# Two narrow attentions: outputs divided once per batch by turned sums, and token roots taken as a power on GpSimd

## The chip, the cores and the metric

One Trainium2 chip, one of its cores. The time is the device time of one execution in microseconds (us). The engines named below are TensorE (PE, with PEld for its weight loads), VectorE (DVE), ScalarE (ACT), GpSimd (POOL) and SyncE (SP, which issues the DMAs). They run side by side and wait for one another through semaphores.

## The reference, cut to what matters

A model of four layers, each a cross-attention and a feed-forward part, over x of 8 batches x 128 tokens x 256 features. The change touches the cross-attentions of the second and the fourth layer:

```
x = x + tanh(g_xattn[l]) * xattn_l(layernorm(x), ctx_1024)
# layer 1: 16 heads of 16 dims, 112 keys, and a second attention ("dca") over 16 more keys
q = _ln(x @ Wq + bq, qn_w, qn_b);  k, k_dca likewise
ctx = softmax(q k^T / 4) v  +  softmax(q k_dca^T / 4) v_dca ;  out = ctx @ Wo + bo
# layer 3: 32 heads of 8 dims, 128 keys, queries and keys turned by an axial rope
out = softmax(q k^T / sqrt(8)) v @ Wout + bout
```

A softmax's weights are exp(s - max) divided by their sum; dividing each head's output by the sum gives the same.

## The kernel before, in words

The program is one list of instructions per engine, in the order of 16 stages (8 kinds of layer part, two halves of the batches each). Stages 4 and 5 are the first narrow attention (`s == 2`, called the first below), 12 and 13 the second (`s == 6`). Class `Narrow` is their table: a loop over slots `v`, and in every slot each engine does its share for units that started at different times. `slots` gives the unit that starts in `v`. In the second attention a batch has 4 units, here A, B, C, D, each of two groups of 4 heads (512 columns of scores). In the first it has 3: A and B, of two groups of 4 heads with 112 keys each, and C, the dca unit of 256 columns.

In slot `v` the engines do, in this order:

- PE: `scores` of unit v; `turn_weights` (transposes of the weights) of unit v-2; `values` (the product with v, gathered in bank 5) of unit v-3; then by the tables `x_at`, `finish_at`, `project_at` and `turn_at` transposes of the next stage's x, the output projection of a finished batch (`finish`, first[t]+U+3, U being the units of a batch), the projection of queries, and the turning of a batch's queries.
- DVE: `maximum` of unit v, first group; `inverse_sums` of unit v-1, which waits for its exponentials; `maximum`, second group; `copy_turned` of unit v-2; `narrow_residual`; and parts of the next layernorm (`rows`), of the queries (`tokens`) and so on.
- ACT: copies of turned weights of unit v-2 between the `exponentials` of unit v (four a group, each with its accumulated sum in `n_sum`); at `out_at` (slot of C of the next batch) the copy of bank 5 to `n_out`, which `finish` needs and after which bank 5 is free for the next batch's `values`.
- POOL: `row_rstd`; the normalisation of unit v's weights (line 1635), for which `turn_weights` waits; `spread_k` and `pad_v`, which lay out keys and values of the next batch; `add_bias`.

`tokens` prepares the queries of a pair of batches in the first attention: bias, squares, sums over 16, and 1/sqrt by an integer seed and three Newton steps on DVE, 12 small operations of 128x32.

Of the kernel before, what the change touches and what calls it, by code (L numbers as in the profile page):

```python
# [36 lines left out]
P = 128  # L37
# [31 lines left out]
class Narrow:  # L69


    def __init__(self, s):
# [16 lines left out]
        if s == 2:  # L89
            self.residual_at, self.spread_at, self.rstd_at, self.centre_at = 0, 1, 2, 2  # L90
            self.x_at = {3: (1, 0), 4: (1, 1), 25: (2, 0), 26: (2, 1)}
            self.project_at = {5: 2, 7: 3}
            self.token_at = {5: [(2, 0)], 6: [(2, 1)], 7: [(2, 2)], 8: [(2, 3), (3, 0)], 10: [(3, 1)], 11: [(3, 2)],
                             13: [(3, 3)]}
            self.turn_back_at = None
        else:
            self.residual_at, self.spread_at, self.rstd_at, self.centre_at = 1, 1, 2, 3
            self.x_at = {4: (1, 0), 5: (1, 1), 24: (2, 0), 25: (2, 1)}
            self.project_at = {6: 2, 8: 3}
            self.token_at = {6: [(2, 0)], 7: [(2, 1)], 8: [(3, 0)], 9: [(3, 1)]}  # L100
# [41 lines left out]
    def accumulating(self, v):  # L142

        return any(self.first[t] + OUT_LAG <= v < self.out_at(t) for t in range(B))

# [18 lines left out]
def build(nc, dram, out):  # L164
    with ExitStack() as ctx:
# [51 lines left out]
        n_sum = sb("n_sum", [P, 4, 16])  # L217
# [76 lines left out]
        n_out = X[:, 512:768]  # L294
        kbd, vpad = ring(H, 0, 2), ring(H, 1024, 2)
# [91 lines left out]
        n_var, n_rstd, n_bias = sem("n_var"), sem("n_rstd"), sem("n_bias")  # L387
        n_qread, n_y, n_res = sem("n_qread"), sem("n_y"), sem("n_res")
# [119 lines left out]
        def _(pe):  # L508
# [424 lines left out]
            def narrow(n, beside):  # L933
# [21 lines left out]
                def shared_free(v):  # L955

                    pe.wait_ge(n_qread, na.batch_base // 2 + 2 + sum(at < v for at in na.project_at))
                    for c in range(2):
# [48 lines left out]
                def turn_weights(f, step):  # L1007

                    g, k, gi = step
                    pe.wait_ge(n_pn, gi + 1)  # L1010
# [34 lines left out]

                pe.wait_ge(c_v, na.batch_base + B)
# [20 lines left out]
                for v in range(na.last + FINISH_LAG + 1):  # L1067
# [6 lines left out]
                    if v - TURN_LAG in na.slots:  # L1074
                        t, f, steps = na.slots[v - TURN_LAG]
                        for step in steps:
                            turn_weights(f, step)
                    if v - OUT_LAG in na.slots:
                        side_read(v)
                        values(*na.slots[v - OUT_LAG])  # L1080
                    if v in na.x_at:
# [39 lines left out]
        def _(act):  # L1121
# [258 lines left out]
            def narrow(n, beside):  # L1380
# [23 lines left out]
                def exponentials(v, f, j, step):  # L1404
# [3 lines left out]
                    p = np_ring[s][na.np_slot[gi]]  # L1408
                    act.wait_ge(n_nb, gi + 1)
                    if na.np_before[gi] is not None:  # L1410
                        act.wait_ge(n_ptm, na.np_before[gi] + 1)
                    if f == "dca":
                        nc.scalar.activation(p[:, 0:256], dca_diff, ACT.Exp).then_inc(n_ex, 1)
                        return
                    for u in range(4):
# [1142 lines left out]
```

## Time and profile before

| | |
|---|---|
| median of 3 runs | 1178.77 us (1177.69 to 1179.26) |
| the profiled execution | 1173.02 us, its span 1171.2 us |
| mean granted TensorE clock | 0.965 |
| loop of the first attention | from 479 to about 587 us |
| loop of the second attention | from 866 to about 997 us |

The profile is of one execution, 1173.02 us long; the span is from its first to its last instruction. Times in the rows below are from the span's start. A timeline row gives start, length, engine, line, operation, output <- inputs, and in brackets the idle time before it with the engine and line that ended it. The granted clock is a share of 2.4 GHz: 0.50 is the level of 1.2 GHz.

### The profile page before, as it was taken

To read this page: it belongs to the slowest core of one execution; us is meant where nothing else is said; L and a number is where in the kernel's file an instruction comes from. 1 tells how busy PE (TensorE), PEld (TensorE's weight loads), DVE (VectorE), ACT (ScalarE), POOL (GpSimd) and SP (SyncE) were. 2 spreads that over 40 slices of the span, in tenths; PEclk is the share of its full clock that TensorE was granted. 3 is DMA by queue.
4 is the path that set the end of the run, shared out by engine and by line. 5 is a ranking of instruction groups with operands and counts; after the bars stand their busy time and mean duration, and the time that the engine had idled before them with its cause. 6 is when DMAs were issued, how large, how long until landed. Compare 5 with 4: busy or idle time off the path is not lost.

```text
span 1171.2 us, 17909 instructions
## 1 busy us (share of the span) xinstructions
PE 1043.0 (89%) x6084; PEld 810.0 (69%) x6084; DVE 724.1 (62%) x1568; ACT 612.5 (52%) x1996; POOL 413.6 (35%) x440
## 2 busy tenths in 40 slices
PE   6888898999999899787778998998878988799998
PEld 2678775899787788554467987896545555567775
DVE  4688824775276641368766725735757777866645
ACT  5756645784222211377756614632447898654442
POOL 0555312652374300356623301210108787750000
PEclk9999999999999899899999999998978999899999
DMA  9111100001000000400041000000020000000000
GB/s 309 32 36 55 38 18 0 19 2 52 23 1 1 1 1 1 179 2 1 1 173 49 1 1 1 2 1 27 1 104 3 2 1 2 1 1 1 18 1 18
DMA packets 14153, 34.49 MB, mean 29 GB/s; under 512 B 4080, under 2 KB 7792, under 8 KB 13040
## 3 DMA queue, kind: packets, MB, share of 16 engines
q1 hardware_dynamic: 14064, 33.35, 8.2%
q8 instruction: 50, 0.82, 0.3%
q14 instruction: 39, 0.32, 0.1%
HBM read 32.30 MB, written 1.05 MB: 28 GB/s over the span
## 4 chain that ended last, share of the span: by engine, by line
PE 57%; DVE 23%; ACT 9%; POOL 5%; issue 4%; DMA 1%; DVEq 0%; SPq 0%; ACTq 0%; POOLq 0%
PE bank L572 10%; PE bank L759 7%; PE bank L856 6%; PE bank L824 4%; PE bank L792 4%; PE bank L598 3%; ACT S L1417 3%; PE bank L660 3%; PE bank L634 2%; ACT S L1225 2%; PE bank L524 2%; DVE R L1709 2%; DVE neg_max L1712 1%; PE bank L1003 1%; POOL q_rstd L1528 1%
## 5 line engine op out<-in xcount | busy, mean ns | idle before, releaser
L1417 ACT ACTIVATE S<-bank,n_max 128x128 f32<-128x128 f32 (+1 forms) x320 | 112.7, 406 | 20.3 <-DVE n_max L2293 20.1
L572 PE MATMUL bank<-A,H 128*128 128x256 f32 x512 | 114.1, 380 | 1.3 <-DVE q_var L1708 1.3
L1545 POOL TENSOR_TENSOR S<-S,row_sum 128x512 f32<-128x512 f32 x64 | 66.7, 1041 | 134.4 <-DVE row_sum L1705 129.0
L1635 POOL TENSOR_TENSOR S<-S,n_sum 128x512 f32<-128x512 f32 (+2 forms) x84 | 83.1, 1008 | 75.6 <-DVE n_sum L2303 74.9
L572 PEld LDWEIGHTS bank<-A,H 128*128 128x128 f32 x512 | 96.0, 190 | 15.6 <-DVE q_var L1708 1.4
L2293 DVE TENSOR_REDUCE n_max<-bank 128x4 f32<-128x512 f32 (+1 forms) x96 | 61.4, 642 | 35.5 <-PE bank L1003 34.6
L1225 ACT ACTIVATE S<-bank,neg_max,q_rstd 128x128 f32<-128x128 f32 x128 | 57.0, 458 | 48.0 <-DVE neg_max L1712 48.0
L1417 ACT ACTIVATION_READ_ACCUMULATOR S<-bank,n_max 128x1 f32 x320 | 78.8, 248 | 0.0
L1016 PEld LDWEIGHTS bank<-consts,S 128*128 128x128 f32 (+1 forms) x328 | 37.0, 146 | 54.1 <-POOL S L1635 42.3
L1276 ACT ACTIVATE S<-bank 128x512 f32<-128x512 f32 x32 | 19.1, 598 | 98.6 <-PE bank L759 98.6
L1016 PE MATMUL bank<-consts,S 128*128 128x128 f32 (+1 forms) x328 | 51.7, 296 | 19.1 <-POOL S L1635 12.8
L1225 ACT ACTIVATE S<-bank,neg_max 128x128 f32<-128x128 f32 x128 | 45.3, 366 | 44.8 <-DVE neg_max L1709 44.8
L660 PE MATMUL bank<-S,ctx_tok 128*128 128x128 f32 x512 | 68.4, 277 | 0.0
L1705 DVE TENSOR_TENSOR S<-bank,S 128x512 f32<-128x512 f32 x32 | 22.1, 692 | 71.4 <-PE bank L759 70.1
L660 PEld LDWEIGHTS bank<-S,ctx_tok 128*128 128x128 f32 x512 | 63.4, 194 | 0.2
L1929 DVE COPY H<-bank 128x512 f32<-128x512 f32 x64 | 44.0, 687 | 31.6 <-PE bank L660 30.9
L792 PE MATMUL bank<-Bw,S 128*128 128x256 f32 x256 | 61.9, 387 | 0.0
L1528 POOL TENSOR_TENSOR q_rstd<-q_var,minus_half 128x4 f32<-128x4 f32 x32 | 32.2, 1007 | 80.8 <-DVE q_var L1708 80.8
L1003 PE MATMUL bank<-H,X 32*128 32x512 f32 (+1 forms) x192 | 57.5, 681 | 0.1
L1705 DVE TENSOR_TENSOR S<-bank,H 128x512 f32<-128x512 f32 (+1 forms) x48 | 33.2, 691 | 38.8 <-PE bank L838 34.1
L792 PEld LDWEIGHTS bank<-Bw,S 128*128 128x128 f32 x256 | 49.1, 194 | 8.4 <-issue 1.4
L1202 ACT ACTIVATE S<-bank 128x512 f32<-128x512 f32 x64 | 38.7, 604 | 30.0 <-PE bank L598 30.0
(332 smaller groups left out, 2866.0 us busy)
## 6 DMA issues: line engine op xcount, KB each, us to landing
Bw<-in_L_wo SPq DMA_DIRECT2D x2, 2048.0 KB, 12.1
Bw<-in_moe_w SPq DMA_DIRECT2D x1, 3072.0 KB, 13.5
A<-in_moe_w SPq DMA_DIRECT2D x1, 2992.0 KB, 10.7
A<-in_L_wq SPq DMA_DIRECT2D x1, 2048.0 KB, 12.7
Bw<-in_L_wqT SPq DMA_DIRECT2D x1, 2048.0 KB, 8.0
x_sb<-in_x SPq DMA_DIRECT2D x2, 512.0 KB, 8.7
A<-in_L_wk SPq DMA_DIRECT2D x1, 1024.0 KB, 8.3
Bw<-in_L_wvT SPq DMA_DIRECT2D x1, 1024.0 KB, 5.6
```

The source lines that it names most:

```text
L572: mm = nc.tensor.matmul(bank[6 + b // 2][:, (b % 2) * D:(b % 2 + 1) * D], heads[:, h, b * P:(b + 1) * P], out_w[s][:, h, :], start=(h == 0 ...
L660: mm = nc.tensor.matmul(bank[5 + 2 * (h % 2)][:, b * P:(b + 1) * P], ctx_tok[:, CB * c + b, :], pt_ring[h % 2][:, b * P:(b + 1) * P], star ...
L759: mm = nc.tensor.matmul(bank[2 * which + i % each][:, :], weights[:, f, :], x[:, f, :], start=(f == 0 and q == 0), stop=(f == 1 and q == 2))
L792: mm = nc.tensor.matmul(bank[6 + b // 2][:, (b % 2) * D:(b % 2 + 1) * D], gated[m % 4][0:w, b * P:(b + 1) * P], ff0_down[0:w, m, :], start ...
L856: mm = nc.tensor.matmul(bank[6 + f][:, :], weights, h, start=(m == 0 and q == 0), stop=(m == size - 1 and q == 2))
L1003: mm = nc.tensor.matmul(dst[:, 0:w], nqT[bt % 2][rows, f * P:(f + 1) * P], kbd[f][rows, 0:w], start=True, stop=True)
L1016: mm = nc.tensor.transpose(bank[na.pt_bank[gi]][0:w, u * P:(u + 1) * P], np_ring[s][na.np_slot[gi]][:, u * w:(u + 1) * w], ident)
L1225: e = nc.scalar.activation(p_ring[h % 4][:, cols], bank[2 + h % 2][:, cols], ACT.Exp, bias=neg_max[:, h, b:b + 1], scale=q_rstd[:, h, b:b ...
L1417: e = nc.scalar.activation(p[:, cols], bank[na.s_bank[gi]][:, cols], ACT.Exp, bias=n_max[:, slot, 4 * j + u:4 * j + u + 1], accum_out=n_su ...
L1545: nc.gpsimd.tensor_tensor(v, v, broadcast(row_sum[:, h, :], [P, CB, P]), ALU.mult)\
L1635: nc.gpsimd.tensor_tensor(p, p, broadcast(total, [P, m, w]), ALU.mult).then_inc(n_pn, 1)
L2293: nc.vector.tensor_reduce(top, sc, AX, ALU.max, negate=True).then_inc(n_nb, 1)
```

## The change

The weights are no longer normalised in the two attentions (but for the dca unit). The exponentials' sums of a whole batch gather in `n_sum` (`[P, 2, 32]`). Once per batch DVE takes the reciprocal of the sums, written out 256 wide (each head's sum repeated over its 16 or 8 dims), PE turns it into bank 7 (`spread_scales`), ACT copies that to `spread_sums`, and DVE multiplies bank 5 by it into `n_out` (`scale_output`), in place of ACT's copy. `turn_weights` waits for the exponentials alone. The dca weights are divided by their own sum and multiplied by the main sum, so that one scale serves both. In the first attention the token roots go to POOL: squares, a power of -1/2 over 128x32, and the multiplication; DVE keeps the sums. The tables of some slots move.

```diff
@@ Narrow tables
-            self.residual_at, self.spread_at, self.rstd_at, self.centre_at = 0, 1, 2, 2
-            self.x_at = {3: (1, 0), 4: (1, 1), 25: (2, 0), 26: (2, 1)}
-            self.project_at = {5: 2, 7: 3}
+            self.residual_at, self.spread_at, self.rstd_at, self.centre_at = 0, 0, 1, 1
+            self.x_at = {2: (1, 0), 3: (1, 1), 25: (2, 0), 28: (2, 1)}
+            self.project_at = {4: 2, 7: 3}
+            self.root_at = {6: 2, 9: 3}
...
-            self.project_at = {6: 2, 8: 3}
+            self.project_at = {8: 2, 9: 3}
@@ tensor
+                def spread_scales(t):
+                    pe.wait_ge(n_rs, na.batch_base + t + 1)
+                    for f in range(2):
+                        mm = nc.tensor.matmul(bank[7][:, D + f * P:D + (f + 1) * P], inverse_sums[:, f * P:(f + 1) * P], ident,
+                                              start=True, stop=True)
+                    mm.then_inc(n_scale, 1)
@@ scalar, at out_at
-                            act.wait_ge(n_otm, na.group_base + (t + 1) * na.n)
...
-                            nc.scalar.activation(n_out, bank[5][:, 0:D], ACT.Copy).then_inc(n_otc, 1)
+                            act.wait_ge(n_scale, na.batch_base + t + 1)
...
+                            nc.scalar.activation(spread_sums, bank[7][:, D:2 * D], ACT.Copy).then_inc(n_scaled, 1)
@@ gpsimd
+                def token_roots(a):
+                    pool.wait_ge(t_var, a + 1)
...
+                    nc.gpsimd.tensor_tensor(root, q_ss[:, 0, :], minus_half.broadcast_to([P, 32]), ALU.pow)\
...
+                    nc.gpsimd.tensor_tensor(q, q, broadcast(root, [P, 32, 16]), ALU.mult).then_inc(n_tok, 1)
...
-                            nc.gpsimd.tensor_tensor(p, p, broadcast(total, [P, m, w]), ALU.mult).then_inc(n_pn, 1)
@@ vector
+                def invert_sums(v, t, f, steps):
+                    if v != na.first[t] + na.units_each - 1:
+                        return
...
+                    nc.vector.reciprocal(inverse_sums.rearrange("p (h d) -> p h d", d=na.hd),
+                                         total.unsqueeze(2).broadcast_to([P, D // na.hd, na.hd])).then_inc(n_rs, 1)
+                def scale_output(t):
+                    dve.wait_ge(n_otm, na.group_base + (t + 1) * na.n)
+                    dve.wait_ge(n_scaled, na.batch_base + t + 1)
...
+                    tt(n_out, bank[5][:, 0:D], spread_sums, ALU.mult).then_inc(n_otc, 1)
```

The lists of instructions show where this lands. First DVE in the second attention, in the middle of its loop, from unit C of one batch to unit A of the next. Before (n_max is the maximum of a group, H the copy of turned weights, x_sb the residual, xn rows of the next layernorm):

```order
L2293 TENSOR_REDUCE n_max<-bank1 128x4
L2303 RECIPROCAL n_sum<-n_sum 128x8
L2293 TENSOR_REDUCE n_max<-bank3 128x4
L2312 COPY H<-bank4 128x512
L1708 TENSOR_SCALAR xn<-x_sb,mv,x_rstd 128x256 x2
L2293 TENSOR_REDUCE n_max<-bank0 128x4
L2303 RECIPROCAL n_sum<-n_sum 128x8
L2293 TENSOR_REDUCE n_max<-bank2 128x4
```

Now, the same place (X is `n_out`, bank5 the gathered output, the 128x256 H `inverse_sums`):

```order
L2337 TENSOR_REDUCE n_max<-bank3 128x4
L2376 COPY H<-bank4 128x512
L1760 TENSOR_TENSOR X<-bank5,H 128x256
L1763 TENSOR_SCALAR xn<-x_sb,mv,x_rstd 128x256 x2
L2337 TENSOR_REDUCE n_max<-bank0 128x4
L2337 TENSOR_REDUCE n_max<-bank2 128x4
L2376 COPY H<-bank4 128x512
L2376 COPY H<-bank6 128x512
L2337 TENSOR_REDUCE n_max<-bank1 128x4
L2356 RECIPROCAL H<-n_sum 128x256
L2337 TENSOR_REDUCE n_max<-bank3 128x4
```

The small reciprocal of every unit is gone; the multiplication by the scales stands ahead of unit D's maxima, and the wide reciprocal between the two maxima of the next A.

ACT around the same unit C, before and now (in turn: unit C's exponentials, the copy of bank 5 or of bank 7, and unit D's exponentials):

```order
L1417 ACTIVATE S,n_sum<-bank3,n_max 128x128 x4
L1451 ACTIVATE X<-bank5 128x256
L1417 ACTIVATE S,n_sum<-bank0,n_max 128x128 x4
L1417 ACTIVATE S,n_sum<-bank2,n_max 128x128 x4
L1401 ACTIVATE H<-bank6 128x512
```

```order
L1449 ACTIVATE S,n_sum<-bank3,n_max 128x128 x4
L1481 ACTIVATE H<-bank7 128x256
L1449 ACTIVATE S,n_sum<-bank0,n_max 128x128 x4
L1449 ACTIVATE S,n_sum<-bank2,n_max 128x128 x4
L1429 ACTIVATE H<-bank6 128x512
```

The place in ACT's list is the same; what it copies is another bank.

POOL in the first attention around slot 6, now (H<-A 128x448 is `spread_k`, COPY H<-A is `pad_v`, q_ss the token roots, n_sum the dca weights):

```order
L1687 TENSOR_TENSOR R<-R,n_sum 128x256
L1594 COPY H<-A 128x2x4x16
L1653 TENSOR_TENSOR q_ss<-q_ss,minus_half 128x32
L1657 TENSOR_TENSOR xn<-xn,q_ss 128x512
L1603 TENSOR_TENSOR H<-A,consts 128x448
L1645 TENSOR_TENSOR S<-xn 128x512
```

The power of 128x32 and its multiplication stand ahead of the `spread_k` that slot 9's scores need.

## Rows read from the trace of the kernel before

**Rows 1.** Groups of instructions by form, POOL: busy us, mean ns, idle before.

```profile
L1635 POOL TENSOR_TENSOR S<-S,n_sum 128x512 f32<-128x512 f32 x64 | 65.4, 1042 | 54.3 <-DVE n_sum L2303 53.6
...
L1670 POOL TENSOR_TENSOR trig<-trig,minus_half 128x32 f32<-128x32 f32 x4 | 21.7, 5414 | 14.9 <-DVE trig L1708 14.9
```

**Rows 2.** Busy time by stretch, the two starts and a batch of the second attention.

```profile
479.00:498.00 19.00, 10.93 (x56) 6.29 (x56) 9.29 (x26) 8.72 (x43) 10.39 (x11) 0.75 0.70 276
866.00:891.00 25.00, 18.51 (x84) 9.67 (x82) 16.13 (x33) 14.40 (x69) 11.63 (x11) 0.57 0.32 124
950.00:964.00 14.00, 12.98 (x126) 7.47 (x128) 11.97 (x27) 13.27 (x69) 11.71 (x15) 1.00 0.00 1
```

**Rows 3.** Timeline of ACT, second attention, one batch to the next.

```profile
945.61 0.55 ACT L1451 ACTIVATE X<-bank 128x256 f32<-128x256 f32 x1
945.88 0.54 ACT L1417 ACTIVATE S<-bank,n_max 128x128 f32<-128x128 f32 x1
949.80 0.60 ACT L1401 ACTIVATE H<-bank 128x512 f32<-128x512 f32 x1 [0.84 <-PE bank L1016]
...
959.49 0.42 ACT L1451 ACTIVATE X<-bank 128x256 f32<-128x256 f32 x1
```

**Rows 4.** Timeline of PE, the same batch.

```profile
946.41 0.64 PE L1039 MATMUL bank<-H 128*32 128x128 f32 x16 [1.01 <-ACT X L1451]
...
948.04 1.13 PE L1003 MATMUL bank<-H,X 32*128 32x512 f32 x4
949.10 1.09 PE L1016 MATMUL bank<-consts,S 128*128 128x128 f32 x8
```

**Rows 5.** Timeline of DVE, the same batch.

```profile
949.20 0.69 DVE L2293 TENSOR_REDUCE n_max<-bank 128x4 f32<-128x512 f32 x1 [1.33 <-PE bank L1003]
951.07 0.48 DVE L1712 SCALAR_TENSOR_TENSOR x_sb<-bank,tg,x_sb 128x256 f32<-128x256 f32 x1
957.87 1.51 DVE L1708 TENSOR_SCALAR xn<-x_sb,mv,x_rstd 128x256 f32<-128x256 f32 x2
```

**Rows 6.** Waits in the second attention: us in total, times, longest.

```profile
PE bank L1016 <- POOL S L1635: 4.5, 8, 2.5
DVE xn L1705 <- PE bank L737: 3.8, 2, 2.3
```

**Rows 7.** Groups by form, DVE: reciprocals, and another small operation.

```profile
L2303 DVE RECIPROCAL n_sum<-n_sum 128x8 f32<-128x8 f32 x48 | 9.4, 196 | 8.6 <-ACT S L1417 6.7 <-ACT R L1417 1.7
L2303 DVE RECIPROCAL n_sum<-n_sum 128x16 f32<-128x16 f32 x8 | 2.0, 253 | 0.3
L1712 DVE SCALAR_TENSOR_TENSOR q_ss<-newton 128x32 f32<-128x32 f32 x4 | 0.8, 192 | 0.1
```

**Rows 8.** Timeline of PE, DVE and ACT at the second attention's start.

```profile
888.22 2.16 PE L1016 MATMUL bank<-consts,S 128*128 128x128 f32 x8 [2.45 <-POOL S L1635]
887.19 2.82 DVE L1708 TENSOR_SCALAR xn<-x_sb,mv,x_rstd 128x256 f32<-128x256 f32 x4 [2.76 <-POOL x_rstd L1589]
890.88 0.37 ACT L1417 ACTIVATE S<-bank,n_max 128x128 f32<-128x128 f32 x1 [0.91 <-DVE n_max L2293]
```

**Rows 9.** Timeline of DVE and ACT at the first attention's start.

```profile
494.68 1.39 DVE L1708 TENSOR_SCALAR xn<-x_sb,mv,x_rstd 128x256 f32<-128x256 f32 x4 [7.57 <-POOL x_rstd L1589]
496.87 0.35 ACT L1417 ACTIVATE S<-bank,n_max 128x112 f32<-128x112 f32 x1 [5.23 <-DVE n_max L2293]
```

**Rows 10.** Timeline of DVE, first attention: Newton steps and maxima of slots 9, 12, 24.

```profile
517.43 1.86 DVE L1712 SCALAR_TENSOR_TENSOR newton<-newton 128x32 f32<-128x32 f32 x2
522.13 0.62 DVE L2293 TENSOR_REDUCE n_max<-bank 128x4 f32<-128x448 f32 x1
...
534.62 0.59 DVE L2293 TENSOR_REDUCE n_max<-bank 128x4 f32<-128x448 f32 x1
...
578.11 0.39 DVE L2301 TENSOR_REDUCE n_sum<-S 128x16 f32<-128x256 f32 x1
```

**Rows 11.** Timeline of PE, end of the first attention's loop.

```profile
578.36 0.65 PE L1016 MATMUL bank<-consts,S 128*112 128x128 f32 x4 [2.07 <-POOL S L1635]
```

More of the change, by code:

```diff
@@ L957, in shared_free @@
                     pe.wait_ge(n_qread, na.batch_base // 2 + 2 + sum(at < v for at in na.project_at))
+                    pe.wait_ge(n_scaled, na.batch_base + sum(na.out_at(t) < v for t in range(B)))
                     for c in range(2):
@@ L1066, in narrow @@
                     pass
-                for v in range(na.last + FINISH_LAG + 1):
+                for v in range(na.last + FINISH_LAG + 2):
                     if v in na.slots:
@@ L1080, in narrow @@
                         values(*na.slots[v - OUT_LAG])
+                    for t in range(B):
+                        if na.out_at(t) == v:
+                            shared_free(v)
+                            spread_scales(t)
                     if v in na.x_at:
@@ L1408, in exponentials @@
                     p = np_ring[s][na.np_slot[gi]]
+                    t = na.slots[v][0]
                     act.wait_ge(n_nb, gi + 1)
+                    if k == 0 and t >= 2:
+                        act.wait_ge(n_otc, na.batch_base + t - 1)
                     if na.np_before[gi] is not None:
@@ L1435, in narrow @@
                     copy_qT(1)
-                for v in range(na.last + FINISH_LAG + 1):
+                for v in range(na.last + FINISH_LAG + 2):
                     turned = na.slots.get(v - TURN_LAG)
@@ L1620, in narrow @@
                 pad_v(0, 1)
+                if s == 2:
+                    for a in range(2):
+                        token_squares(a)
+                        token_roots(a)
                 for v in range(na.last + FINISH_LAG + 4):
@@ L1623, in narrow @@
                         row_rstd(1, CB, B)
+                    if v in na.project_at and s == 2:
+                        token_squares(na.project_at[v])
                     if v - 2 in na.finish_at and na.finish_at[v - 2] % 2:
@@ L1627, in narrow @@
                             row_rstd(2 + t // 2, t - 1, t + 1)
[L1628 removed]
+                    if v in na.slots and na.slots[v][1] == "dca":
                         t, f, steps = na.slots[v]
[L1630 to L1635 removed]
+                        pool.wait_ge(dca_total, t + 1)
+                        p = np_ring[s][na.np_slot[steps[0][2]]][:, 0:256].rearrange("p (h k) -> p h k", h=16)
+                        nc.gpsimd.tensor_tensor(p, p, broadcast(na.sums(n_sum, t, "dca"), [P, 16, 16]), ALU.mult)\
+                            .then_inc(n_pn, 1)
+                    if v in na.root_at:
+                        token_roots(na.root_at[v])
                     for t in range(1, B):
@@ L2241, in tokens @@
                 q, src, q_rest = q_tok[a], bank[project_bank[a]][:, :], q_tmp[s][a]
-                v = q.rearrange("p (h d) -> p h d", d=16)
-                x, y, t = (newton[:, k, 0:32] for k in range(3))
                 if part == 0:
@@ L2347, in narrow @@
                 next(beside)
-                for part in range(4 if s == 2 else 2):
+                for part in range(2):
                     tokens(s, 0, part)
                 next(beside)
-                for part in range(4 if s == 2 else 2):
+                for part in range(2):
                     tokens(s, 1, part)
@@ L2364, in narrow @@
                         copy_turned(*na.slots[v - TURN_LAG])
+                    for t in range(B):
+                        if na.out_at(t) == v:
+                            scale_output(t)
                     if v - 1 in na.finish_at:
```

92 lines of the change are left out of this document (54 added, 38 removed).

## The prediction

> **What bounds the kernel now.** The change lies in two loops, some 108 and 131 us of the span, so I read the busy time by stretch first [rows 2]. In the middle of the second attention no engine is full: of 14.00 us PE is busy 12.98, ACT 13.27, DVE 11.97, POOL 11.71, at the high level of the clock. What sets the time there is a ring. I read it from the timelines: a batch's period is from one output copy on ACT to the next, 945.61 to 959.49, 13.9 us. After its copy at 945.61 ACT goes straight on with unit D at 945.88, and PE starts `values` of the next batch at 946.41, after 1.01 us of waiting for that copy [rows 3, 4]. Output projection, scores and the turning of C's weights follow one another until 949.10, and ACT gets C's turned weights at 949.80, having stood 0.84 us [rows 3, 4]. From there ACT is full through A, B and C to the next copy. So the ring is 4.2 us from ACT's copy over PE back to ACT, and then 9.7 us of ACT: six groups of exponentials, 1.4 us each, and three copies. POOL's multiplications are hardly in it: in the whole second attention PE waited for them 8 times, 4.5 us in all, 2.5 of these once, at the start [rows 6, 8]. The reader should note that POOL's removed work is large and its waits are small.
>
> **What is removed.** The 64 multiplications of 128x512 at 1.04 us [rows 1] and 32 smaller ones in the first attention: nearly 100 us of POOL, of which only the waits count. The Newton steps on DVE are in the way in the first attention: two of 128x32 took 1.86 us beside a POOL multiplication, while such an operation takes 0.19 alone, and ACT got its maximum of slot 9 only at 522.13 [rows 7, 10].
>
> **What is added, and the unknown price.** DVE takes one reciprocal of 128x256 per batch, 16 in all. No row has this width. Two bounds: such an operation with the pace of the others is no longer than the 0.48 us of a 128x256 operation on bank 7 [rows 5]; the reciprocals of 8 and 16 columns took 0.196 and 0.253 us [rows 7], 0.0071 us a column, which for 240 columns more than 16 gives 1.96. I take 1.96, since the slope is the row of the same operation; other operations of 32 columns take 0.19, so the 0.057 between 8 and 16 isn't a fixed cost. The Trainium skill ("VectorE: DVE Perf Modes", section "First, the fixed hardware budget") says that the reciprocal is an iterative division with a repeat count of 8; at that page's 0.96 GHz this would be 2.1 us, an estimate, and the sum would be about 2 us longer than mine. DVE's multiplication by the scales costs 0.42 to 0.48 [rows 5]. ACT's copy keeps its place and size. PE's two extra matmuls a batch, about half of the 1.1 us that a transposing slot takes [rows 4], fall in slots where it waits for ACT: nothing, and 0.5 us a batch at most if that cover is gone.
>
> **Second attention, steady part.** (a) The multiplication stands between ACT's copy and PE's `values`: +0.4. Behind it on DVE are D's maxima, so D's exponentials no longer start at 945.88 but after 0.42 + 0.69 us more, at about 947.3; they end at 950.1, when C's turned weights (949.80 + 0.4 = 950.2) arrive, so this delay is just covered by ACT's old gap. (b) The reciprocal stands between A's two maxima. It can start once D's exponentials end, at 950.35, and ends at 952.3; the maximum of 0.69 makes it 953.1. ACT has done A's first group at 950.2 + 0.5 + 1.4 = 952.1 and stands 1.0 us. (c) The copies of turned weights behind it on DVE, for which PE and then B's maxima wait, give 0.3 more. Sum +1.7 a batch. In every second batch two layernorm rows (1.51 us beside POOL's work, half of that without [rows 5, 9]) stand between the multiplication and D's maxima, no longer covered: +0.6. Mean +2.0. There are 6 such periods from A of batch 1 to A of batch 7, +12.0, and +0.7 in the last batch. Taken off: in the first two DVE stands 3.8 us for the projection of queries [rows 6], which can absorb 2.0; in the last, with the next stage's transposes, 1.2. Steady part: +9.5.
>
> **Second attention, start.** PE stood 2.45 us for POOL, which was behind with keys, bias and row roots, and DVE stood 2.76 us for `x_rstd` [rows 8]. With POOL empty both are ready in time, and the four rows take 1.4 instead of 2.82 us. DVE comes to slot 4's maximum 4.2 us earlier, gives about 1.2 back to the first reciprocal: −3.0. Second attention: +6.5.
>
> **First attention.** At its start DVE stood 7.57 us for the row roots behind POOL's normalisations, ACT 5.23 for DVE [rows 9]. The new order puts the roots first; ACT should start slot 3 at about 492.3 in place of 496.9: −4.6. From there the same two additions come in: between A's maxima now stand a reduction of about 0.4, the small reciprocal of 0.25 [rows 7], a small multiplication of 0.2 and the wide reciprocal of 1.96, 2.8 to 2.9 us, of which ACT can cover 1.3 with the first group. Adding up a batch as above (copy 0.4, multiplication 0.4, rows of the layernorm 0.8, first maximum 0.7, reciprocals 2.9, second maximum 0.6, then ACT's 6.0 us of A's second group, B, C and copies) gives 11.7. Before, slots 12 to 24 took 534.62 to 578.11, 10.9 a batch [rows 10]: +0.8 four times, +3.2. Between, slots 3 to 12, the Newton steps vanish, worth 3 us at slot 9 and 3 at slot 12; but POOL's power over 128x32 takes 5.41 us [rows 1], and the `spread_k` for slots 9 and 12 is queued behind it and its multiplication. By my reckoning slot 9's keys are there 2.5 us and slot 12's 1.5 us late, and the two new additions take 0.8 to 1.5 a batch: slot 12 ends up 3.6 us early. At the end PE's 2.07 us wait for POOL goes [rows 11]. First attention: −3.6 + 3.2 − 2.0 = −2.4.
>
> The two early powers, in the feed-forward part ahead, cost nothing: PE's matmuls of that part fill it and it reads the queries only at the part's end; without that cover 2 x (5.41 + 1.04) us would show.
>
> **Sum.** +6.5 − 2.4 = +4.1. Against its own time the profiled execution would go from 1173.0 to 1177.1; it was 5.7 us under the median of the runs, so for the median I forecast 1178.8 + 4.1 = **1183 us**.
>
> **The rivals.**
> 1. *The wide reciprocal is cheap*, 0.5 us. Then (b) and most of (c) vanish, 1.1 us in 7 periods of the second attention and 1.5 in 7 of the first: 18 us less, 1165. For it: no row of that width. Against it: the slope. It decides the sign from 1.65 us down, since each 0.1 us is worth 1.4 in 14 periods. Chance 0.12.
> 2. *The relief at the two starts is larger.* Both starts ran with the clock at 0.75 and 0.57 of full [rows 2], having fallen after PE stood; if PE stands less, and the level of 2.4 GHz is held some 8 us more in each, that is 4 us of PE's work each time: 8 us less, 1175. Against it: ACT and DVE are in the chain there too. The Trainium skill ("SBUF — State Buffer", "Who interferes with whom") has GpSimd and a VectorE operation of two SBUF inputs or two ports block each other; the 1.86 us for two small operations agrees, and by that rule an emptier POOL speeds up quantisation as well, a gain that I count only for the layernorm rows. Chance 0.19.
> 3. *The terms cancel*: ACT's gap and the waits for projections absorb half of the steady part; 1177 to 1181. The trace speaks for it in the first two periods only. Chance 0.13.
> 4. *POOL's power holds the first attention up more*: if the keys of slots 9 and 12 are each 4 us late, and PE's clock falls in the gaps as at the starts, +8 more: 1191. Chance 0.11.
> 5. The forecast, 1180 to 1189 as its own range: 0.45.
>
> **Range and chances.** What a measurement can tell from no change is about 0.2%, 2.4 us. From rival 2's 1175 with some of what lies below it, to rival 4: 1169 to 1192. That leaves out rival 1 and about half of a tenth above. Faster: rivals 1 and 2, 0.31. Within 0.2%: rival 3, 0.13. Slower: 0.56.
>
> **What would show it.** The 128x256 reciprocal's mean: 1.9 to 2.2 us, and ACT standing about 1 us for the second maximum in each A. PE's wait for `values` ended by DVE in place of ACT. The period of the second attention at 15.5 to 16 in place of 13.9 us; of the first at 11.7 in place of 10.9 late in its loop. Slot 3's exponentials of the first 4.6 us earlier; POOL's `spread_k` ending PE's waits at slots 9 and 12. The forecast fails if the reciprocal is short, if ACT isn't held up by DVE, or if the starts give back over 12 us.

## The result and the profile after

| | before | after |
|---|---|---|
| median of the first four runs of each, us | 1179.0 | 1198.3 |
| range of these runs, us | 1177.7 to 1180.6 | 1192.6 to 1200.0 |
| profiled execution, time / span, us | 1173.0 / 1171.2 | 1199.3 / 1197.5 |
| mean granted clock | 0.965 | 0.953 |

The ratio after to before is 1.0165, 95% interval 1.0123 to 1.0206: slower by 19 us. The forecast was 1183, range 1169 to 1192. The sign is right and the size is far off, outside the range. The kernel before itself, measured 23 to 25 times with each group of experiments below, lies between 1171.7 and 1184.7 us, so its profiled 1173.0 is at the low end and the profiled pair differs by more, 26.3 us, than the medians do.

To share out these 26.3 us, take the first instruction of each stretch: the attention scores, the first matmul of the stage between the attentions, and the router of the last stage. A row gives minimum, median and maximum duration, then the first and last start in us. First the kernel before:

```profile
L1003 PE MATMUL bank<-H,X x192: 536/640/1217, 479.3 to 986.5; 32*128 32x512 f32 x128, 64*128 64x448 f32 x64
L928 PE MATMUL bank<-w,xqT x16: 269/273/282, 587.3 to 605.1; 128*128 128x256 bf16 x16
L810 PE MATMUL bank<-Bw,T x32: 179/262/263, 997.9 to 1090.8; 128*128 128x16 f32 x32
```

The same three in the changed kernel:

```profile
L1016 PE MATMUL bank<-H,X x192: 536/640/1218, 479.8 to 1005.7; 32*128 32x512 f32 x128, 64*128 64x448 f32 x64
L940 PE MATMUL bank<-w,xqT x16: 272/273/283, 591.0 to 608.8; 128*128 128x256 bf16 x16
L822 PE MATMUL bank<-Bw,T x32: 179/263/376, 1020.4 to 1115.2; 128*128 128x16 f32 x32
```

With the first maximum of the second attention (867.80 before, 871.42 after) that makes: ahead of the first attention +0.5; first attention 108.0 to 111.2, **+3.2** (forecast −2.4); between the two, −0.1; second attention 130.1 to 149.0, **+18.9** (forecast +6.5); the last stage to the end of the span, 173.3 to 177.1, **+3.8** (forecast 0; its code is unchanged).

What DVE and POOL do now, by form (busy us, mean ns, idle before):

```profile
L2356 DVE RECIPROCAL H<-n_sum 128x256 f32<-128x256 f32 x16 | 27.9, 1746 | 2.9 <-ACT S L1449 2.9
L1760 DVE TENSOR_TENSOR X<-bank,H 128x256 f32<-128x256 f32 x16 | 6.8, 425 | 36.0 <-ACT H L1481 19.9 <-issue 16.1
L1653 POOL TENSOR_TENSOR q_ss<-q_ss,minus_half 128x32 f32<-128x32 f32 x4 | 21.7, 5420 | 6.3 <-DVE q_ss L1763 6.3
```

The wide reciprocal costs 1.75 us. The 64 products of [rows 1] are gone. The 0.425 us multiplication is cheap, but DVE stands 36.0 us ahead of its 16 copies. Where a row says "issue", ACT's copy L1481 has just ended: at 940.54 + 0.50, the multiplication follows at 941.12. One batch of the second attention, to set beside [rows 3 to 5]; DVE first:

```profile
941.12 0.42 DVE L1760 TENSOR_TENSOR X<-bank,H 128x256 f32<-128x256 f32 x1 [2.35 <-issue]
941.46 0.73 DVE L1763 TENSOR_SCALAR xn<-x_sb,mv,x_rstd 128x256 f32<-128x256 f32 x2
942.23 1.29 DVE L2337 TENSOR_REDUCE n_max<-bank 128x4 f32<-128x512 f32 x2
...
945.89 1.75 DVE L2356 RECIPROCAL H<-n_sum 128x256 f32<-128x256 f32 x1 [0.58 <-ACT S L1449]
947.56 0.63 DVE L2337 TENSOR_REDUCE n_max<-bank 128x4 f32<-128x512 f32 x1
```

ACT:

```profile
940.54 0.50 ACT L1481 ACTIVATE H<-bank 128x256 f32<-128x256 f32 x1
942.95 0.37 ACT L1449 ACTIVATE S<-bank,n_max 128x128 f32<-128x128 f32 x1 [1.92 <-DVE n_max L2337]
...
945.71 0.64 ACT L1429 ACTIVATE H<-bank 128x512 f32<-128x512 f32 x1
...
948.22 0.37 ACT L1449 ACTIVATE S<-bank,n_max 128x128 f32<-128x128 f32 x1 [0.48 <-DVE n_max L2337]
...
954.45 0.60 ACT L1429 ACTIVATE H<-bank 128x512 f32<-128x512 f32 x1 [1.26 <-PE bank L1032]
```

PE:

```profile
941.80 0.64 PE L1055 MATMUL bank<-H 128*32 128x128 f32 x16 [0.91 <-DVE X L1760]
...
948.93 1.90 PE L1032 MATMUL bank<-consts,S 128*128 128x128 f32 x8 [1.37 <-DVE H L2376]
950.75 1.08 PE L1055 MATMUL bank<-H 128*32 128x128 f32 x16
```

Read them as one chain. ACT copies the spread sums; DVE, which has waited 2.35 us for that, multiplies and only then takes D's maxima; ACT, with nothing left but D, has stood 1.92 us. In slot A the reciprocal holds up the second maximum (0.48 us of ACT) and the copy of turned weights (1.37 us of PE). Just behind that, eight transposes take 1.90 us in place of 1.09, and `values` 1.08 in place of 0.64: the granted clock has fallen to 0.50, the 1.2 GHz level, and ACT pays 1.26 us more in slot C. The same wait of 1.37 us one batch earlier, at 933.23, was not followed by a fall.

The waits of the second attention that answer to [rows 6] (total us, times, longest):

```profile
ACT S L1449 <- DVE n_max L2337: 25.1, 23, 5.6
PE bank L1032 <- DVE H L2376: 9.2, 10, 1.8
PE bank L1055 <- DVE X L1760: 5.8, 7, 1.0
```

### The profile page after: what moved, and what is told of

It is laid out like the page before. It is cut to its first block and busy times, and to the rows that moved or that the text cites. A ratio compares the mean times of both kernels' runs of the same rounds, so it can differ in the third digit from the quotient of the medians.

```text
span 1197.5 us, 17982 instructions
## 1 busy us (share of the span) xinstructions
PE 1058.3 (88%) x6140; PEld 826.1 (69%) x6148; DVE 728.0 (61%) x1508; ACT 614.4 (51%) x1996; POOL 347.0 (29%) x356
## 5 line engine op out<-in xcount | busy, mean ns | idle before, releaser
L1449 ACT ACTIVATION_READ_ACCUMULATOR S<-bank,n_max 128x1 f32 x320 | 71.3, 223 | 0.0
L1603 POOL TENSOR_TENSOR H<-A,consts 128x448 f32<-128x448 f32 (+1 forms) x32 | 31.6, 990 | 134.5 <-PE bank L1016 98.7
```

The source lines that it names most:

```text
L1449: e = nc.scalar.activation(p[:, cols], bank[na.s_bank[gi]][:, cols], ACT.Exp, bias=n_max[:, slot, 4 * j + u:4 * j + u + 1], accum_out=tota ...
```

## The experiments

The first group tells apart three theories. A: the reciprocal's place in DVE's row costs. B: the late spread and the moved projection cost. C: the clock falls whatever the order is. All ratios are to the kernel before, run beside each group.

**1. The reciprocal behind the second maximum and the copies.**

```diff
                     if unit and len(unit[2]) > 1:
                         maximum(v, unit[1], 1, unit[2][1])
                     if v - TURN_LAG in na.slots:
                         copy_turned(*na.slots[v - TURN_LAG])
+                    if v - 1 in na.slots:
+                        spread_inverse(v - 1, na.slots[v - 1][0])
...
```

`spread_inverse` holds the wide reciprocal, which has left `invert_sums`.

> The 256-wide reciprocal is moved on VectorE behind the slot's second maximum and its copies of turned weights; nothing else changes. Theory A (VectorE's row in order is what costs: the 1.75 us reciprocal stands between the two maxima of each batch's slot A): ScalarE's wait of about 1.0 us for the second maximum and TensorE's wait of about 1.4 us for the turned copies go, 16 times less what else covers them: 1186 to 1191 us. Theory B (the multiplication's wait for ScalarE's last copy, and the projection moved to slots 8 and 9, hold most): 1194 to 1198. Theory C (the granted clock falls whatever the order is): 1196 to 1200.

Measured: 1198.56 us (1194.96 to 1201.08), 1.0167 [1.0132, 1.0203], the changed kernel's own time. Theory A, as a matter of place, falls for the wide reciprocal. Its trace, DVE and then ACT:

```profile
946.83 1.74 DVE L2362 RECIPROCAL H<-n_sum 128x256 f32<-128x256 f32 x1
...
948.79 1.28 DVE L2337 TENSOR_REDUCE n_max<-bank 128x4 f32<-128x512 f32 x2
949.51 0.37 ACT L1449 ACTIVATE S<-bank,n_max 128x128 f32<-128x128 f32 x1 [0.63 <-DVE n_max L2337]
```

ACT now gets A's second maximum in time and stands 0.63 us for the next slot's first one, queued behind the same 1.74 us. The wait has moved by one slot. The residual, for which PE waits in slots 8 and 24 (below), stands behind the reciprocal as before. The clock no longer falls in the middle of the loop, and that period is 15.47 us in place of 17.08; but the one with the transposes of x is 21.28 in place of 19.68, and there the clock now stays at 0.50 from 979.8 to 986.6.

**2. A narrow reciprocal, spread by a copy, in the old place.**

```diff
-                    nc.vector.reciprocal(inverse_sums.rearrange("p (h d) -> p h d", d=na.hd),
-                                         total.unsqueeze(2).broadcast_to([P, D // na.hd, na.hd])).then_inc(n_rs, 1)
+                    small = newton[:, 0, 0:D // na.hd]
+                    link(nc.vector.reciprocal(small, total))
+                    nc.vector.tensor_copy(inverse_sums.rearrange("p (h d) -> p h d", d=na.hd),
+                                          small.unsqueeze(2).broadcast_to([P, D // na.hd, na.hd])).then_inc(n_rs, 1)
```

> The reciprocal is taken of 16 or 32 columns (0.25 to 0.3 us) and a copy spreads it to 256 columns, in the same place between the maxima. The copy of 256 f32 columns with a broadcast input is put at 0.3 to 0.45 us, so about 1.1 us of VectorE is saved per batch. Theory A: 1188 to 1193, a little less gain than moving it altogether. Theories B and C: 1195 to 1199. If a broadcast input makes the copy as slow as the reciprocal (over 1.5 us), no change under any theory.

Measured: 1177.58 us (1174.73 to 1182.50), 0.9997 [0.9972, 1.0023]. No theory had expected this much: taken over the whole kernel, **the loss of the change is gone**, about 21 us. By form:

```profile
L2357 DVE RECIPROCAL newton<-n_sum 128x32 f32<-128x32 f32 x8 | 2.8, 348 | 2.9 <-ACT S L1449 2.9
L2358 DVE COPY H<-newton 128x256 f32<-128x256 f32 x16 | 7.6, 475 | 0.5
```

For 32 columns and the copy that is 0.82 us in place of 1.75, for 16 columns (0.25) 0.73: about 0.95 saved in each of 16 batches, 15 us. The medians fell by 21. In the second attention's trace from 884 us on, where the changed kernel's clock falls three times, it stays at 1.00.

Shared out as above, this run's profile has 104.2 us for the first attention (108.0 before, 111.2 in the change) and 137.7 for the second (130.1 and 149.0). So the second attention is still 7.6 us longer than before; the first is 3.8 us shorter and pays for half of that. Outside the two, the last stage is 4.7 us longer, and 2.9 us less lie ahead of the first attention.

**3. The spread first in its slot.** PE's transposes of the inverse sums and ACT's copy of them stand ahead of the slot's other work, on both engines; the inverse has been ready for two slots.

```diff
                 for v in range(na.last + FINISH_LAG + 2):
+                    for t in range(B):
+                        if na.out_at(t) == v:
+                            shared_free(v)
+                            spread_scales(t)
                     if v in na.slots:
                         scores(*na.slots[v])
...
```

> TensorE's transposes of the inverse sums and ScalarE's copy of them come first in the slot in which the output is finished, not last, so that the multiplication waits for TensorE's values alone. Theory A: the idle time ahead of the multiplication (36 us in 16) falls below 15 us, but the reciprocal stays in the way: 1192 to 1196. Theory B: the multiplication comes 1.2 to 1.9 us earlier and each period shortens by about that, 1178 to 1188. Theory C: 1196 to 1200.

Measured: 1189.92 us (1185.51 to 1192.41), 1.0093 [1.0056, 1.0129]: 8 us less than the change. DVE's idle time ahead of the multiplication fell from 36.0 to 8.7 us:

```profile
L1760 DVE TENSOR_TENSOR X<-bank,H 128x256 f32<-128x256 f32 x16 | 6.8, 422 | 8.7 <-PE bank L1047 6.8 <-PE bank L1055 1.9
```

Three consecutive periods of the second attention, multiplication to multiplication, are 13.72, 13.82 and 13.83 us, those of the kernel before; the changed kernel had 15.64, 17.08 and 15.03. So the late spread costs, as B has it, though the time lies between the ranges of A and B; the rest of this kernel's loss lies in the periods around them: 24.64 us with the projections, 20.35 with the transposes of x. The first of these is longer than the changed kernel's 21.75, and the edit itself has a part in that. At the head of slot 6 the spread now waits for ACT's copy of x:

```profile
892.23 0.72 PE L1066 MATMUL bank<-consts,H 128*128 128x128 f32 x4 [2.42 <-ACT T L1153]
```

Behind this wait the clock stands at 0.50 until 903.0, that is for the first 5 us of the period, which starts at 897.94.

**4. The roots alone.** The kernel before, with the powers on GpSimd and the change's tables of the first attention (but the transposes of x in slots 25 and 26 as before), weights still normalised on GpSimd.

```diff
...
+                    if v in na.root_at:
+                        token_roots(na.root_at[v])
...
```

> The kernel before, with the token roots as a power on GpSimd and the first attention's tables of the change (its transposes of x at 25 and 26 kept), but with the weights normalised on GpSimd as before. If all of the loss is the normalisation's: 1172 to 1179, the start of the first attention 2 to 4 us earlier, less what GpSimd's full row gives back. Rival: the powers (5.4 us each) stand ahead of GpSimd's normalising products, which the turning of weights waits for, and cost 2 to 5 us each at slots 6 and 9: 1182 to 1188.

Measured: 1180.19 us (1173.48 to 1185.66), 1.0004 [0.9974, 1.0034]: neither gain nor loss. PE, scores of slots 9 and 12:

```profile
518.98 1.95 PE L1005 MATMUL bank<-H,X 64*128 64x448 f32 x4 [4.17 <-POOL H L1575]
536.14 1.99 PE L1005 MATMUL bank<-H,X 64*128 64x448 f32 x4 [5.51 <-POOL H L1575]
```

With GpSimd's row still full, the power (5.4 us) makes the keys 4.2 and 5.5 us late. The rival's mechanism is there, yet the first attention as a whole is only 2.2 us longer in the profile (110.2 against 108.0), and the medians don't show it. So the roots alone cost nothing that can be measured, and the loss of the change comes with the new normalisation.

The second group asks what holds 24.6 and 20.4 us in those two periods. First PE in slots 8 and 24 of the kernel before, a projection and a transpose of x that wait for the residual:

```profile
907.85 1.97 PE L737 MATMUL bank<-Bw,T 128*128 128x256 f32 x8 [1.21 <-DVE x_sb L1712]
...
965.55 0.63 PE L515 MATMUL bank<-consts,xn 128*128 128x128 f32 x4 [1.03 <-DVE x_sb L1712]
```

In the changed kernel's slot 8, DVE and PE:

```profile
907.84 1.74 DVE L2356 RECIPROCAL H<-n_sum 128x256 f32<-128x256 f32 x1
...
910.64 0.48 DVE L1767 SCALAR_TENSOR_TENSOR x_sb<-bank,tg,x_sb 128x256 f32<-128x256 f32 x1
911.37 3.65 PE L749 MATMUL bank<-Bw,T 128*128 128x256 f32 x8 [2.56 <-DVE x_sb L1767]
```

and in slot 24:

```profile
981.64 0.63 PE L527 MATMUL bank<-consts,xn 128*128 128x128 f32 x4 [2.93 <-DVE x_sb L1767]
```

Both use bank 7, which `shared_free` gives out only when DVE's residual has read it, and the residual stands behind the reciprocal of that very slot. The waits have grown from 1.21 to 2.56 us and from 1.03 to 2.93. Behind each the clock falls: a projection of 1.99 us takes 3.65. In run 2, where the reciprocal is narrow, the same two waits are 1.70 and 1.91 us, and the clock doesn't fall. No run moves the residual ahead of the reciprocal, so what this wait costs by itself is not shown.

**5. The early spread with the tables of before in the second attention** (projections in slots 6 and 8).

```diff
-            self.project_at = {8: 2, 9: 3}
-            self.token_at = {8: [(2, 0)], 9: [(2, 1), (3, 0)], 10: [(3, 1)]}
+            self.project_at = {6: 2, 8: 3}
+            self.token_at = {6: [(2, 0)], 7: [(2, 1)], 8: [(3, 0)], 9: [(3, 1)]}
...
```

Since slot 6 is also one with an early spread, the projections now wait for ACT's copy of their own slot too (`shared_free(v, 1)`).

> The early spread of the run before, and in the second attention the projections and query tokens back in the slots they had before the change (6 and 8, in place of 8 and 9). The trace of the early spread shows TensorE idle for 2.6 us in slot 8, until VectorE's residual behind the reciprocal, and 24.6 us from the second to the third multiplication where undisturbed batches take 13.7 to 13.9. Theory D (work that waits for the residual of a slot A stands behind the reciprocal): at slot 6 there is no such wait, and 3 to 6 us go: 1184 to 1187. Rival (the projection costs its 5 us wherever it stands): 1188 to 1192.

Measured: 1190.27 us (1184.61 to 1191.92), 1.0106 [1.0073, 1.0140]: no gain. The period with the projections is 22.16 in place of 24.64 us, but that with the transposes of x is 23.10 in place of 20.35. Theory D is not settled by this: the second projection is left in slot 8 and still waits 2.78 us for the residual, with the clock at 0.50 behind it. In the other period, whose code is that of run 3, PE's wait for the residual is the same (2.56 us, 2.57 there), but the clock stays at 0.50 for nearly 14 us on end.

**7. The early spread with TensorE kept busy** through the waits of slots 8 and 24; the transposes added compute nothing that is used.

```diff
...
+                    if s == 6 and v in (8, 24):
+                        gi = na.slots[v - TURN_LAG][2][0][2]
+                        pe.wait_ge(n_ptc_a, na.turned_copy(gi)[1])
+                        for u in range(20):
+                            nc.tensor.transpose(bank[na.pt_bank[gi]][:, u % 4 * P:(u % 4 + 1) * P], ident, ident)
```

> The early spread, and TensorE given 20 transposes of the identity (about 2.7 us at full clock, results unused) in slots 8 and 24 of the second attention, where it otherwise stood idle for 2.6 us before the granted clock fell to 0.50. If the idle time makes the clock fall, the clock stays at 1.00 there and 24.6 and 20.4 us between multiplications shorten by 3 to 5 us each: 1181 to 1185, though TensorE has more to do. If the clock falls whatever TensorE does, or the wait for the residual is the whole cost: 1189 to 1193.

Measured: 1188.36 us (1182.95 to 1191.84), 1.0093 [1.0059, 1.0128]: against run 3 the medians show nothing. The profile, which is of this kernel's fastest run (1182.95), shows the local effect. PE in slot 8:

```profile
904.27 1.97 PE L749 MATMUL bank<-Bw,T 128*128 128x256 f32 x8 [0.33 <-DVE x_sb L1772]
```

and the windows behind both waits (duration; busy time of PE, PEld, DVE, ACT, POOL; granted clock, DMA share, GB/s):

```profile
898.00:910.00 12.00, 11.67 (x93) 8.22 (x94) 8.33 (x14) 7.01 (x38) 1.33 (x2) 1.00 0.01 1
966.00:974.00 8.00, 5.92 (x48) 3.69 (x48) 2.48 (x4) 5.03 (x23) 1.04 (x1) 1.00 0.01 3
974.00:978.00 4.00, 4.00 (x30) 2.65 (x28) 2.41 (x4) 2.79 (x14) 0.29 (x1) 0.57 0.00 0
```

PE's wait in slot 8 is 0.33 us instead of 2.56, the clock stays at 1.00, the projection takes 1.97 us instead of 3.15, and the period 21.12 instead of 24.64. Not all of these 3.5 us are the filling's: from the multiplication to the projection run 3 took 11.24 us (897.94 to 909.18) and this one 9.36 (894.91 to 904.27), and these 1.9 us lie ahead of the filled place, where run 3's clock stayed low for longer behind the wait of slot 6. Behind slot 24 the clock holds too, until PE waits 1.99 us in slot 26, by the program for ScalarE's copy of x (the row names no releaser); then it falls there, and that period is 19.71 against 20.35. Where one gap was filled, the clock fell at the next.

**6. Narrow reciprocal, early spread and tables of before together.**

> The three together: reciprocal of 16 or 32 columns with a copy that spreads it, spread first in the slot, tables of before in the second attention. If the costs of the reciprocal's width (21 us measured), of the late spread (9 us) and of the tables (3 to 6) are separate: 1163 to 1168, some 1% under the kernel before. If they are one slack counted twice (VectorE late by either): 1170 to 1175.

Measured: 1174.72 us (1164.36 to 1176.77), 0.9978 [0.9956, 1.0000]. Its three undisturbed periods are 12.74 to 12.82 us, a microsecond under the kernel before. The savings don't add up: 21 us by the one and 8 by the other gave 24 together, as its second case had it.

**8, 9. The same with the transposes of x in other slots** (25 and 26 in run 8, 24 and 28 in run 9, in place of 24 and 25). Run 9:

```diff
-            self.x_at = {4: (1, 0), 5: (1, 1), 24: (2, 0), 25: (2, 1)}
+            self.x_at = {4: (1, 0), 5: (1, 1), 24: (2, 0), 28: (2, 1)}
```

> The three together, and the transposes of x in the second attention in slots 25 and 26 in place of 24 and 25, since slot 24 waits for the residual that VectorE does in that slot (2.57 us in the early spread, 1.03 before). Against the three together: 1 to 3 us less if that wait lets the clock fall there too, no change if the narrow reciprocal has already taken it away; 1161 to 1168.

> As the three together, with the second attention's transposes of x in slots 24 and 28. In the three together they stand in 24 and 25, and the early transposes of the sums in slot 26 wait about 2 us for ScalarE's copy of those of slot 25 (the trace of the filled run shows 1.99 us, and the clock falls to 0.50 behind it). Without that wait: 1170 to 1173, 0.3 to 0.6% under the kernel before. If another wait takes its place in slot 28 (it is a slot A, too): 1173 to 1176.

Measured: 1173.93 us, 0.9983 [0.9960, 1.0006], and 1173.06 us, 0.9960 [0.9934, 0.9986]. The second is faster than the kernel before; neither can be told from the run with slots 24 and 25. Run 8 was expected at 1161 to 1168 and missed that. In run 9 another wait took the place of the one removed: PE stands 1.66 us for the residual in slot 28, and the clock falls behind it.

**10. As 9, with the narrow reciprocal and its copy behind the second maximum and the copies.**

> As the run with slots 24 and 28, with the narrow reciprocal and its spreading copy (0.65 us together) behind the second maximum and the copies of turned weights. Theory A's place effect, small because the reciprocal is narrow: ScalarE gets the second maximum 0.5 us earlier, TensorE its copies too, the residual comes no earlier: 0 to 4 us less than that run. Rival, from the wide reciprocal moved back, which gained nothing: no difference, within 1.5 us.

Measured: **1169.14 us** (1166.59 to 1170.46), **0.9933 [0.9908, 0.9958]**: 9 us faster than the kernel before, some 30 faster than the change. DVE in the batch that answers to the one above:

```profile
947.77 0.41 DVE L1760 TENSOR_TENSOR X<-bank,H 128x256 f32<-128x256 f32 x1
```

The multiplication waits for nothing, and its periods are 12.70 to 12.77 us. Against run 9 it is 3.9 us less. The two intervals just overlap, but they share the runs of the kernel before; of run 9's 12 times only 3 lie below the highest of run 10's 8 (1170.46). So the place, which was worth nothing for the wide reciprocal, very probably is worth some 4 us for the narrow one, in the kernel that also has the other two changes.

**11. Narrow reciprocal and early spread, with the change's own tables.**

> The narrow reciprocal and the early spread, with the change's own tables. Against the narrow reciprocal alone (1177.6): 3 to 6 us less if the late spread costs its 1.8 us per batch in the second attention once VectorE is relieved. Against the three together (1174.7): the difference is what the tables of the second attention cost, 0 to 3 us (the tables alone moved the early spread by nothing): 1172 to 1177.

Measured: 1174.61 us (1167.98 to 1181.48), 0.9981 [0.9953, 1.0008]. Beside run 6's 1174.72 the tables of the second attention cost nothing that the medians show. The profiles have 138.5 us for the second attention here and 134.4 in run 6, but this one is of its kernel's slowest run (1181.48).

**12. The changed kernel once more.**

> The changed kernel unaltered, as a control on the same chip as its three variants, since the runs of each kernel scatter by up to 1%: a ratio to the kernel before of 1.012 to 1.021 as measured first, and a fall of the granted clock to 0.50 in the last stage at the place where the first profile shows it, if that belongs to the kernel; a ratio nearer 1.008 and no such fall if the first measurement caught it by chance.

Measured: 1199.69 us, 1.0186 [1.0152, 1.0220]. The loss is confirmed. One of its six runs took 4845 us, like no other here; the ratio leaves it out and nothing explains it.

## Why the prediction was right or wrong

**What bounds the kernel: right.** The ring over ACT, PE and back is what the additions lengthen, and POOL's 100 us of removed work brought a few us at the starts. [rows 6] were read up to 990 us; up to the loop's end PE waited for POOL 10 times, 5.6 us in all, which changes nothing.

**The wide reciprocal: 1.746 us, taken as 1.96.** The bounds of 0.48 and 1.96 hold it, and the slope was the better guide: from 32 columns (0.348) to 256 it is 6.2 ns a column, where 8 to 16 had given 7.1. The repeat count in the Trainium skill ("VectorE: DVE Perf Modes", "First, the fixed hardware budget") pointed to 2.1 us, an estimate; the trace is below both.

**(a), the multiplication: right.** From ACT's output copy to its copy of C's turned weights the kernel before took 4.05 to 4.19 us in the middle of the loop (945.61 to 949.80). The changed kernel takes 5.06 and 5.17 (940.54 to 945.71) where layernorm rows or an addition of the queries stand behind the multiplication on DVE, and 4.62 where nothing does: +1.0 and +0.4, as I had it. ACT's old gap of up to 0.84 us is gone, used up by its new wait of 1.15 or 1.92 us for D's maxima.

**(b) and (c): right in kind, half the size.** ACT stood 0.3 to 0.5 us where I had 1.0, PE up to 1.4 for the copies where I had 0.3. From C's turned weights to the next output copy the first and the third of three periods without projections or transposes of x are 0.8 and 0.7 us longer than before, where I had +1.3; the second, in which the clock falls, is 2.5 longer. So the agreement of the sum is partly luck: the three periods took 15.64, 17.08 and 15.03 us, 15.9 on average, where I forecast 15.5 to 16, but the 17.08 has the fall of the clock in it that I had not priced. In experiment 1, without this fall, the same three are 15.62, 15.47 and 14.96.

**The step that failed: the periods that I took as giving something back.** This is where 9.5 of the second attention's missing 12.4 us are. I let DVE's waits for the projections absorb 2.0 us and the next stage's transposes 1.2. ACT's output copies of before, beside [rows 3]:

```profile
900.83 0.56 ACT L1451 ACTIVATE X<-bank 128x256 f32<-128x256 f32 x1
918.28 0.47 ACT L1451 ACTIVATE X<-bank 128x256 f32<-128x256 f32 x1
...
974.79 0.43 ACT L1451 ACTIVATE X<-bank 128x256 f32<-128x256 f32 x1
```

and the multiplications that answer to them:

```profile
903.73 0.42 DVE L1760 TENSOR_TENSOR X<-bank,H 128x256 f32<-128x256 f32 x1 [2.47 <-ACT H L1481]
925.48 0.42 DVE L1760 TENSOR_TENSOR X<-bank,H 128x256 f32<-128x256 f32 x1 [2.37 <-issue]
...
973.23 0.42 DVE L1760 TENSOR_TENSOR X<-bank,H 128x256 f32<-128x256 f32 x1 [2.35 <-issue]
992.91 0.42 DVE L1760 TENSOR_TENSOR X<-bank,H 128x256 f32<-128x256 f32 x1 [2.46 <-issue]
```

The first period went from 17.45 to 21.75, +4.3 where I had about +1; the one with the transposes of x from 15.30 (959.49 to 974.79) to 19.68, +4.4 where I had +0.8; the last batch's, 7.91 to 11.21, +3.3 where I had +0.7. In sum nothing was absorbed. I looked for who waits for DVE's maxima and copies, and not at the third thing that the reciprocal stands ahead of, the residual, behind which PE's projections and transposes queue for bank 7: these waits grew by 1.35 and 1.9 us, and the clock fell behind both. How the two extra amounts divide between the wait, the clock and the additions of every batch, no run separates.

**The clock, unpriced.** I had the clock only in rivals, in 2 as a gain and in 4, for the first attention, as a loss; the sum had nothing for it. In the second attention, the starts aside, the clock of before stays at 1.00 from 892 us on, while the changed kernel falls to 0.50 three times, for 3 to 4 us each, each time behind a wait of PE, of 2.56, 1.37 and 2.93 us, that is new or longer than before. A wait of this length doesn't always do it: behind another of 1.37 us in the same trace, and behind those of 1.70 and 1.91 in experiment 2, the clock held. In experiment 7's profile there is no fall at the two filled places; what all falls together cost could not be separated from the waits. That they make a delay dearer than its own length agrees with experiment 2, where 15 us less of DVE's work gave 21 us, but is argued from it, not shown.

**The second attention's start: right in sign, half the size.** At slot 4's first maximum the gain is 3.0 us (890.16 to 890.74, where the loop had begun 3.6 later), but there I had 4.2; behind the first reciprocal, where I had 3.0, it is 1.5 (second maximum 890.87 to 893.01), and at the first multiplication 0.7 is left (900.83 to 903.73). That is 2.3 of the missing 12.4.

**The first attention: −2.4 forecast, +3.2 measured.** At the start, slot 3's exponentials began at 495.61, not 492.3 ([rows 9] had 496.87). DVE and POOL there:

```profile
486.58 4.38 DVE L1763 TENSOR_SCALAR xn<-x_sb,mv,x_rstd 128x256 f32<-128x256 f32 x4 [0.37 <-POOL x_rstd L1619]
486.51 0.93 POOL L1603 TENSOR_TENSOR H<-A,consts 128x448 f32<-128x448 f32 x1
...
488.47 2.34 POOL L1638 TENSOR_TENSOR x_sb<-x_sb,X 128x1024 f32<-128x1024 f32 x1
```

The four layernorm rows, 1.39 us before, now meet POOL's key spread and bias and take 4.38: 3.0 of the 4.6 us that I promised. I had cited the rule of the Trainium skill for this ("SBUF — State Buffer", "Who interferes with whom") for a gain and not seen that the earlier roots move DVE's rows into POOL's busiest microseconds; the trace agrees with it against me. Slot 12's scores waited for the keys as forecast:

```profile
531.10 1.99 PE L1016 MATMUL bank<-H,X 64*128 64x448 f32 x4 [2.35 <-POOL H L1603]
```

with slot 12 ending 1.7 us early and not 3.6. The period, 532.96 to 580.38 in four batches, is 11.86 against a forecast of 11.7: right, +4.0 in four batches where I had +3.2. The end of the loop lost 1.4 us where I had taken off 2.0: POOL's wait is gone, but the last batch's reductions, both reciprocals and the multiplication follow one another on DVE.

**The rivals.** Rival 1 would have made the change pay at a reciprocal of 0.5 us. Experiment 2 made the step cost 0.73 to 0.82 and came to the kernel before, 0.9997; the forecast threshold of 1.65 us was far too high, since it rested on the same short sum. Rival 4 named a 4 us wait for keys, which the change (2.35 us) has less and experiment 4 has in full. Of rival 2's relief nothing came: from the second attention's first maximum to the return of the full clock it is 23.6 us before and 23.0 after. Rival 3's cancelling, the absorbed waits, failed with the step above.

**The last stage, +3.8 us, is open.** Both kernels have the same wait there; before, then the kernel of experiment 2:

```profile
1088.30 1.06 PE L870 MATMUL bank<-consts,R 128*128 128x128 f32 x8 [0.99 <-DVE R L2122]
1089.20 1.86 PE L810 MATMUL bank<-Bw,T 128*128 128x16 f32 x16
```

```profile
1088.63 1.79 PE L882 MATMUL bank<-consts,R 128*128 128x128 f32 x8 [0.99 <-DVE R L2177]
1090.21 3.44 PE L822 MATMUL bank<-Bw,T 128*128 128x16 f32 x16
```

After 0.99 us of idle time in either, the clock holds in one and falls to 0.50 in the other. It held in the profiles of the kernel before and of experiment 4, and fell in both of the change and in those of all ten other kernels with the new normalisation, the fastest among them. Twelve against two speaks for something in the program rather than chance, though the last stage's own code is unchanged; what carries it there is open.

## What to carry to other kernels

When work is put into an engine's row, list everything behind it up to its next idle time, buffers that are only given back there among it, and who waits for each; the piece that was thought of last here, a residual that frees a bank, lies in two of the three stretches that were most underestimated. Time that an engine spends waiting is not slack that new work can use unless nothing behind the new work is needed sooner. Before arguing about where a long operation stands, make it short: take the reciprocal of the distinct values and spread them by a copy. A transfer between engines whose input is ready two slots early can go to the head of its slot, so that the last consumer waits for one thing only; but see what it waits for there itself (2.42 us for a copy of x in experiment 3). And a kernel that is back at its old time need not be back in every part: look at the split again.

## What the runs showed of the hardware

- VectorE's reciprocal is priced by the column: 0.25 us for 128x16, 0.35 for 128x32, 1.75 for 128x256; the copy that spreads such values to 128x256 took 0.475 us on average.
- GpSimd's power takes 5.42 us for 128x32. Four of VectorE's layernorm operations of 128x256 took 4.38 us beside GpSimd's products and sums in the changed kernel's first attention and 1.39 in the kernel before.
- TensorE's granted clock fell to the 1.2 GHz level behind waits of 1.37, 2.56 and 2.93 us in the changed kernel, and held behind others of 1.37, 1.70 and 1.91 us; behind the same wait of 0.99 us it fell in one kernel and held in another. The kernel before scatters by 1%, from 1171.7 to 1184.7 us, with nothing changed; that the clock is the reason is not shown.
